# Attention matrices loaded one stage ahead, x measured at its last update, and the second attention's rotary step moved behind the fourth tile's maxima

**Profiler page.** The page is one execution under the profiler, slowest core; times in us unless marked ns, Lnnn a source line. Parts: engine busy times, 40 slices in busy tenths (PEclk is TensorE's granted clock), DMA queues, the critical chain, the costliest instruction groups (busy, mean ns, idle before and its releaser), DMA issues. The chain is left out here.

```text
span 2987.5 us, 35806 instructions
## 1 busy us (share of the span) xinstructions
PE 2063.6 (69%) x9194; PEld 1213.8 (41%) x9194; DVE 1755.8 (59%) x6288; ACT 1321.0 (44%) x3567; POOL 1105.6 (37%) x1198
## 2 busy tenths in 40 slices
PE   4657752576777667717677658576488978888767
PEld 3536631333333333303333236354254545445345
DVE  4354447877778777887877433544455454554353
ACT  1121118787777787817778211122033333333421
POOL 0002212677757675735757700000233233233100
PEclk9857755555556555655565578687677968878778
DMA  2021111111111111101110100101221222121011
GB/s 76 0 99 59 59 60 39 34 34 34 41 41 45 38 34 47 44 1 38 43 46 21 70 25 0 22 0 67 60 73 55 66 68 66 48 73 55 19 34 44
DMA packets 106093, 132.97 MB, mean 45 GB/s; under 512 B 45480, under 2 KB 45608, under 8 KB 104976
## 3 DMA queue, kind: packets, MB, share of 16 engines
q1 hardware_dynamic: 105872, 130.61, 14.9%
HBM read 90.28 MB, written 40.24 MB: 44 GB/s over the span
## 5 line engine op out<-in xcount | busy, mean ns | idle before, releaser
L2022 ACT ACTIVATE at0l_sgn<-at0l_rest,at0l_state 128x256 bf16<-128x256 f32 (+2 forms) x648 | 390.3, 607 | 29.9 <-DVE at0l_state L2176 16.1
L1936 PE MATMUL at0l_turned<-at0l_q_stack,at0l_k_stack 50*128 50x512 f32 (+3 forms) x512 | 284.4, 555 | 138.2 <-DVEq L2353 71.1
L1281 DVE CUSTOM_DVE_ANT_0 at1l_s<-at1l_s,at1l_causal 128x128 f32<-128x128 f32 (+3 forms) x512 | 241.3, 516 | 163.6 <-PE at1l_s L1043 158.2
L1917 PE MATMUL at0l_s<-at0l_k_new,at0l_q_new 48*128 48x128 f32 (+3 forms) x512 | 218.5, 600 | 164.5 <-DVE at0l_top L2131 145.6
L2022 ACT ACTIVATE at0l_sgn<-x,at0l_state 128x256 bf16<-128x256 f32 (+2 forms) x504 | 303.6, 606 | 39.2 <-DMA at0l_state<-at_guess_far 24.0
L1175 ACT ACTIVATE at1l_prob<-at1l_turned 128x512 f32<-128x512 f32 (+1 forms) x384 | 180.8, 523 | 258.7 <-PE at1l_turned L1057 258.0
L2036 ACT ACTIVATE at0l_prob<-at0l_turned 128x512 f32<-128x512 f32 (+1 forms) x384 | 183.7, 514 | 230.8 <-PE at0l_turned L1943 228.3
L2084 POOL TENSOR_TENSOR at0l_below<-at0l_rest,at0l_above 128x256 f32<-128x256 f32 (+2 forms) x216 | 195.0, 912 | 230.8 <-DVE at0l_above L2208 230.6
L2096 POOL TENSOR_SCALAR at0l_drop<-at0l_rest,at0l_thr 128x256 bf16<-128x256 f32 (+2 forms) x216 | 264.0, 1238 | 29.8 <-DVE at0l_thr L2235 29.8
L2214 DVE MAX8 at0l_next<-at0l_below 128x8 f32<-128x256 f32 (+2 forms) x384 | 211.2, 553 | 25.8 <-POOL at0l_below L2084 25.8
L2084 POOL TENSOR_TENSOR at0l_below<-x,at0l_above 128x256 f32<-128x256 f32 (+1 forms) x168 | 151.4, 912 | 200.5 <-DVE at0l_above L2208 200.3
(11 more groups left out here) (596 smaller groups left out, 4648.8 us busy)
## 6 DMA issues: line engine op xcount, KB each, us to landing
at1l_qk_far<-at1l_roped SPq DMA_DIRECT2D x32, 512.0 KB, 3.0
at0l_q_new<-at_qk_far SPq DMA_DIRECT2D x192, 64.0 KB, 2.2
at0l_q_stack<-at_qk_far SPq DMA_DIRECT2D x192, 64.0 KB
at1l_q_stack<-at1l_qk_far SPq DMA_DIRECT2D x192, 64.0 KB, 2.3
at1l_k_stack<-at1l_qk_far SPq DMA_DIRECT2D x192, 64.0 KB, 2.2
at_qk_far<-at0p_roped SPq DMA_DIRECT2D x20, 512.0 KB, 2.8
at0l_k_new<-at_qk_far SPq DMA_DIRECT2D x192, 32.0 KB, 1.8
at0l_k_stack<-at_qk_far SPq DMA_DIRECT2D x192, 32.0 KB
```

Of the source, the lines that this page charges most:

```text
L1281: dve.tensor_tensor_reduce(s[k % 3][:, 0:w], s[k % 3][:, 0:w], causal[:, S - w:S], 1.0, 3 * NEG, ALU.add, ALU.max, top[:, p // 2 % 2, j, q ...
L1917: last = pe.matmul(s[b][:, 0:w], q_new[row:row + STACKED, 2 * (u % 2) + pair % 2, t * P:w], k_new[row:row + STACKED, u % 2, 0:w], start=Tr ...
L1936: pe.matmul(bank[:, at:at + (TB - key) * P], k_st[row:row + ROWS, u % 2, key * P:(key + 1) * P], q_st[row:row + ROWS, 2 * (u % 2) + pair % ...
L2022: act.activation(sgn[:, n % 3, 0:w], kept_scores(g, h, t), ACT.Sign, scale=-1.0, bias=state[g % 2][:, MID, col:col + 1], accum_out=signs[: ...
```

**Timings so far.**

| | before |
|---|---|
| median of 3 runs | 2988.25 us |
| profiled execution, its own time | 2989.23 us |
| its span | 2987.5 us |
| TensorE busy | 2063.6 us (69%) |
| VectorE busy | 1755.8 us (59%) |
| ScalarE busy | 1321.0 us (44%) |
| GpSimd busy | 1105.6 us (37%) |
| mean granted TensorE clock | 0.682 of full |
| loop of the second attention, 2100 to 2800 us: TensorE, VectorE busy | 573.07, 357.09 us |
| `bn_stats` in at0's weight stage, first and last start | 172.6, 181.5 us |
| `bn_stats` in at1's weight stage, first and last start | 2054.4, 2063.4 us |

**Task.**

```python
x = L0_attn_hidden_states
x = x + 0.5 * _L0_ffn_ref(_layernorm(x, axis=-1), L0_ffn_W, L0_ffn_b, L0_ffn_A, L0_ffn_Bmat, L0_ffn_LiMEs)
x = x + _L0_attn_ref(_layernorm(x, axis=-1), L0_attn_Wq, L0_attn_Wk, L0_attn_Wv, L0_attn_Wo)
x = x + 0.5 * _L0_ffn_ref(_layernorm(x, axis=-1), L0_ffn_W, L0_ffn_b, L0_ffn_A, L0_ffn_Bmat, L0_ffn_LiMEs)
x = x + 0.5 * _L1_ffn_ref(_layernorm(x, axis=-1), L1_ffn_W_base, L1_ffn_b_base, L1_ffn_lora_A, L1_ffn_lora_B, L1_ffn_router_W, L1_ffn_router_b, L1_ffn_domain_prior, L1_ffn_active)
x = x + _L1_attn_ref(_layernorm(x, axis=-1), L1_attn_wq, L1_attn_wk, L1_attn_wv, L1_attn_wo)
x = x + 0.5 * _L1_ffn_ref(_layernorm(x, axis=-1), L1_ffn_W_base, L1_ffn_b_base, L1_ffn_lora_A, L1_ffn_lora_B, L1_ffn_router_W, L1_ffn_router_b, L1_ffn_domain_prior, L1_ffn_active)
```

```python
q, k, v = (proj(wq), proj(wk), proj(wv))
q = _apply_rope(q, sin, cos)          # x * cos + rotated x * sin
k = _apply_rope(k, sin, cos)
scores = jnp.einsum('bnth,bnsh->bnts', q, k) * (1.0 / math.sqrt(h))
scores = jnp.where(causal, scores, -jnp.inf)
attn = jax.nn.softmax(scores, axis=-1)
out = jnp.einsum('bnts,bnsh->bnth', attn, v)
return jnp.einsum('btc,dc->btd', out, wo)
```

**Change tried.** A new object `Early` holds room for all four matrices of an attention. Their loads are issued by the sync engine in the loop (f1a) or in the route stage (f0a) ahead of the attention, and the attention's weight stage no longer loads. The `bn_stats` of a tile of x is issued, behind a drain, where the tile gets its last value: in the route stage, in f1a's loop, and in the second attention's out projection; the statistics buffer is now kept for the whole kernel. The weight stages of both attentions and of the ffn of the second kind only gather. The ffn of the first kind measures as before. In the second attention, `begin_rope` is called at q == 3, behind `row_max(p, 3)`, and no longer at q == 2.

```diff
@@ -129,17 +129,35 @@
+class Early:
+    def __init__(self, st, matrices):
+        self.matrices = matrices
+        self.raw = st.sb("raw_w", [P, 4, KT, D])
+        self.loaded = [st.sem(f"w_loaded{j}") for j in range(4)]
+def load_early(sp, early):
+    for j, (matrix, n_out) in enumerate(early.matrices):
+        sp.dma_start(early.raw[:, j, 0:n_out // P, :], matrix.rearrange("(a p) i -> p a i", p=P))\
+          .then_inc(early.loaded[j], 16)
 class Weights:
-    def __init__(self, nc, st, ident, x, ln, jobs):
+    def __init__(self, nc, st, ident, x, ln, jobs, early=None):
         self.ident, self.x, self.ln, self.jobs = ident, x, ln, jobs
-        self.raw = st.sb("raw_w", [P, 2, KT, D])
+        if early:
+            self.raw, self.loaded = early.raw, early.loaded
+        else:
+            self.raw = st.sb("raw_w", [P, 2, KT, D])
+            self.loaded = [st.sem("w_loaded0"), st.sem("w_loaded1")]
         self.t = Ring2(st, "wt", len(jobs) * KT)
-        self.loaded = [st.sem("w_loaded0"), st.sem("w_loaded1")]
         self.raw_used = st.sem("raw_used")
         self.hi_ready = st.sem("hi_ready")
-        self.stats = st.sb("stats", [P, NT, 6])
+        self.stats = ln[2]
         self.ve = st.sb("ve", [P, NT])
         self.sd = st.sb("sd", [P, NT])
         self.var_ready = st.sem("var_ready")
@@ -155,16 +173,16 @@
 def turn_weights(pe, w):
-    t = w.t
+    t, slots = w.t, len(w.loaded)
     for j, (_, n_out, _, _) in enumerate(w.jobs):
-        pe.wait_ge(w.loaded[j % 2], 16 * (j // 2 + 1))
+        pe.wait_ge(w.loaded[j % slots], 16 * (j // slots + 1))
         for k in range(KT):
             step = j * KT + k
             if step >= 2:
                 pe.wait_ge(t.free[step % 2], step // 2)
             for a in range(n_out // P):
                 last = pe.transpose(t.bank[step % 2][:, a * P:(a + 1) * P],
-                                    w.raw[:, j % 2, a, k * P:(k + 1) * P], w.ident[:, :])
+                                    w.raw[:, j % slots, a, k * P:(k + 1) * P], w.ident[:, :])
             last.then_inc(t.ready, 1)
         pe.drain().then_inc(w.raw_used, 1)
@@ -215,14 +233,11 @@
     dve.reciprocal(w.ln[1][:, :], w.sd[:, :])
-def prepare_weights(nc, name, ident, x, ln, jobs):
+def prepare_weights(nc, name, ident, x, ln, jobs, early):
     with ExitStack() as ctx:
-        w = Weights(nc, Stage(nc, ctx, name), ident, x, ln, jobs)
+        w = Weights(nc, Stage(nc, ctx, name), ident, x, ln, jobs, early)
         block = ctx.enter_context(nc.Block())
-        @block.sync
-        def _(sp):
-            load_weights(sp, w)
         @block.tensor
         def _(pe):
@@ -235,7 +250,6 @@
         @block.vector
         def _(dve):
-            measure_tiles(dve, w, 0, NT)
             gather_moments(dve, w)
             split_weights(dve, w)
             invert_roots(dve, w)
@@ -246,7 +260,7 @@
     def __init__(self, st, x, ln, ident, t, xn):
         self.x, self.ident, self.t, self.xn = x, ident, t, xn
-        self.mv, self.rs = ln
+        self.mv, self.rs, _ = ln
         self.hi = st.sb("xT_hi", [P, KT, S], F32R)
         self.lo = st.sb("xT_lo", [P, KT, S], F32R)
         self.now = st.sb("now", [P, 2, TB])
@@ -458,7 +472,7 @@
             def _(dve):
                 dve.memset(raw[:, :], 0.0).then_inc(cleared, 1)
                 dve.memset(small[:, :, :], 0.0)
-                measure_tiles(dve, w, 0, 8)
+                gather_moments(dve, w)
                 split_weights(dve, w)
                 dve.drain()
                 dve.wait_ge(loaded, 16 * 11)
@@ -472,14 +486,11 @@
                 dve.tensor_tensor(sel[:, :, :], act_f[:, :].unsqueeze(2).broadcast_to([P, E_ACT, R1]),
                                   consts[:, 8:8 + R1].unsqueeze(1).broadcast_to([P, E_ACT, R1]), ALU.mult)\
                    .then_inc(vec, 1)
-                measure_tiles(dve, w, 8, 12)
                 dve.wait_ge(turned, 1)
                 dve.tensor_copy(lora_bT[:, :], bank[:, :]).then_inc(vec, 1)
-                measure_tiles(dve, w, 12, NT)
                 dve.wait_ge(turned, 2)
                 dve.tensor_scalar(prior[:, :], bank2[:, 164:168], 1e-12, None, ALU.add).then_inc(vec, 1)
                 dve.tensor_copy(small[:, :, 0:36], bank2[:, 0:160].rearrange("p (k c) -> p k c", c=40)[:, :, 0:36])
-                gather_moments(dve, w)
                 dve.wait_ge(built, 1)
                 dve.tensor_tensor(extra["logit_bias"][:, :], bank2[:, 160:164], prior_log[:, :], ALU.add)
                 dve.drain()
@@ -513,7 +524,7 @@
                              in1=rest[:, :], op0=ALU.mult, op1=ALU.add)
-def ffn_loop(nc, name, kind, x, ln, ident, w_hi, w_lo, small_hi, small_lo, stack, extra):
+def ffn_loop(nc, name, kind, x, ln, ident, w_hi, w_lo, small_hi, small_lo, stack, extra, early=None):
     n_small = 48 if kind == 0 else 36
@@ -665,15 +676,24 @@
                     dve.drain().then_inc(left_ready, TB)
                 if not last:
                     norm.vector_norm(dve, i, 1)
+                measured = kind == 1 and out is None
                 for k in range(TB):
                     dve.wait_ge(h_ready, i * TB + k + 1)
                     dve.scalar_tensor_tensor(out=x[:, TB * i + k, :], in0=h[k][:, :], scalar=0.5,
                                              in1=x[:, TB * i + k, :], op0=ALU.mult, op1=ALU.add)\
                        .then_inc(h_free, 1)
+                    if measured:
+                        dve.drain()
+                        dve.bn_stats(ln[2][:, TB * i + k, :], x[:, TB * i + k, :])
             with dve.Fori(0, B - 1) as i:
                 batch(i, last=False)
             batch(B - 1, last=True)
+        if early:
+            @block.sync
+            def _(sp):
+                load_early(sp, early)
         if kind == 1 and out is not None:
             @block.sync
@@ -685,7 +705,7 @@
                 sp.wait_ge(stored, 16 * B)
-def ffn0_route(nc, name, x, ident, stack, extra):
+def ffn0_route(nc, name, x, ln, ident, stack, extra, early=None):
     with ExitStack() as ctx:
@@ -830,10 +850,18 @@
                 dve.wait_ge(*h.at_ready(0, n))
                 dve.scalar_tensor_tensor(out=x[:, n, :], in0=h.bank[n % 2][:, :], scalar=0.5, in1=x[:, n, :],
                                          op0=ALU.mult, op1=ALU.add).then_inc(h.free[n % 2], 1)
-def attention(nc, name, x, ln, ident, a):
+                dve.drain()
+                dve.bn_stats(ln[2][:, n, :], x[:, n, :])
+        if early:
+            @block.sync
+            def _(sp):
+                load_early(sp, early)
+def attention(nc, name, x, ln, ident, a, ahead):
     names = ("Wq", "Wk", "Wv", "Wo")
     wq, wk, wv, wo = (a["L0_attn_" + n] for n in names)
     qk_far = nc.dram_tensor(f"{name}_qk_far", (5 * B, 2, P, S), F32, kind="Internal").ap()
@@ -848,21 +876,28 @@
             wq_s = (sp.sb("wq_hi", [P, KT, D], F32R), sp.sb("wq_lo", [P, KT, D], F32R))
             wk_s = (sp.sb("wk_hi", [P, KT, P], F32R), sp.sb("wk_lo", [P, KT, P], F32R))
             wv_s = (sp.sb("wv_hi", [P, KT, P], F32R), sp.sb("wv_lo", [P, KT, P], F32R))
-            prepare_weights(nc, name + "w", ident, x, ln, [(wq, D, *wq_s), (wk, P, *wk_s), (wv, P, *wv_s),
-                                                           (wo, D, wo_s, None)])
+            with ExitStack() as soon:
+                early = Early(Stage(nc, soon, name + "e"), [(wq, D), (wk, P), (wv, P), (wo, D)])
+                ahead(early)
+                prepare_weights(nc, name + "w", ident, x, ln, [(wq, D, *wq_s), (wk, P, *wk_s), (wv, P, *wv_s),
+                                                               (wo, D, wo_s, None)], early)
             select_project(nc, name + "p", x, ln, ident, a, wq_s, wk_s, wv_s, v_ones, qk_far, guess_far, x_far)
         select_attention_loop(nc, name + "l", x, ident, a, v_ones, wo_s, qk_far, guess_far, x_far)
-def causal_attention(nc, name, x, ln, ident, a):
+def causal_attention(nc, name, x, ln, ident, a, ahead):
     wq, wk, wv, wo = (a["L1_attn_" + n] for n in ("wq", "wk", "wv", "wo"))
     with ExitStack() as ctx:
         st = Stage(nc, ctx, name)
         wq_s, wk_s, wv_s = ((st.sb(n + "_hi", [P, KT, D], F32R), st.sb(n + "_lo", [P, KT, D], F32R))
                             for n in ("wq", "wk", "wv"))
         wo_s = st.sb("wo", [P, KT, D])
-        prepare_weights(nc, name + "w", ident, x, ln, [(wq, D, *wq_s), (wk, D, *wk_s), (wv, D, *wv_s),
-                                                       (wo, D, wo_s, None)])
+        with ExitStack() as soon:
+            early = Early(Stage(nc, soon, name + "e"), [(wq, D), (wk, D), (wv, D), (wo, D)])
+            ahead(early)
+            prepare_weights(nc, name + "w", ident, x, ln, [(wq, D, *wq_s), (wk, D, *wk_s), (wv, D, *wv_s),
+                                                           (wo, D, wo_s, None)], early)
         causal_attention_loop(nc, name + "l", x, ln, ident, a, wq_s, wk_s, wv_s, wo_s)
@@ -1270,7 +1305,7 @@
```

(21 more changed lines are left out.)

**Predicted.** The prediction took chains of waits between engines, not one engine's throughput, as the bound. It summed 2988 - 22 + 2 + 12 + 11 + 4 + 20 to about 3015 us, range 2978 to 3034.

**After the run.** New time over old: 1.0092, so slower.

The changed kernel takes 3021.7 us (median of 5 runs, 3014.79 to 3024.63) beside 2993.88 us for the kernel before in 5 runs (2983.99 to 3001.87): a ratio of 1.0092, 95% interval 1.0065 to 1.0118. The profiled execution took 3024.63 us, its span is 3021.4 us, 33.9 us longer than the span before.

A forecast was written before the change was run, and what follows sets the result against it.

The forecast's parts named there:

- the largest term, the rotary step: Second attention: TensorE's wait shrinks about 0.7 us, but the stall moves and grows, 0.65 us for each of 30 events, +20 us.
- the term for f1a's loop: Ahead of the second attention, four measurements stand ahead of each batch's split: about 2.7 us times 4, 11 us.
- the one for the second attention's out projections: Measuring x in the second attention's out projections exposes 3 to 5 us more, 4 in the sum.
- The strongest way to over 1% slower: Later rotary steps also delay far write and stack loads, over 1 us per event: 3028 us; slower by over 1% 0.38.
- The other rival: At the rotary steps only the shorter first wait counts: 30 times 0.7 us gained, about 2972 us; no chance of its own.
- The weight stages: Both attentions' weight stages: together about 22 us gone, less 1 to 2 us for two added semaphore clears with barriers.
- the two route stages: VectorE idles only 0.33 us beside each update, so each of 16 tiles takes about 0.35 us longer: 11 to 12 us for both.

**Why the prediction was right.**

The forecast was 3015 us, slower but within 1%; measured were 3021.7 us beside 2993.88 us, 27.8 us more, where the sum had said 27. The interval of the ratio (1.0065 to 1.0118) reaches past 1%, so "within 1%" holds for the middle of it and not for all. The direction held, and so did the largest term, the rotary step, by its size and by the order of work behind it. That the sum came out within 1 us is luck in part: the term for f1a's loop was too small by 7 us, the one for the second attention's out projections too large by 3 us or more, a wait for GpSimd was missing, and one stretch that nobody changed became shorter.

**The main cause is the rotary step's new place.** The prediction said that moving it behind the fourth tile's maxima would shrink TensorE's one wait but leave VectorE idle until the fourth scores, and put the rotary step ahead of the next pair's first maxima, 20 us in all for 30 steps. With the step alone moved back, the changed kernel took 3001.63 us, 20.1 us less; with the step alone moved in the kernel before, it took 3015.66 us beside 2995.43 us, 20.2 us more. From the first to the last score, TensorE's idle time rose from 102 to 122 us in the changed kernel, at nearly the same busy time (562.0 and 563.6 us) and granted clock (0.78 and 0.79). With the step put back it was 110 us, and the same matmuls were busy for 9 us less than in the changed kernel. So waiting is most of the loss, but a single profile doesn't fix its share to better than 8 us.

**The factors were not those of the prediction.** It took 0.65 us for each of 30 steps. In the timelines 8 of the 30 steps, those followed by the projection of v, show neither wait in either kernel. At a step of q, a wait of 1.76 us became waits of 0.80 and 1.35 us, 0.4 us more. At most steps of k, waits of 1.76 and 0.54 us became 0.80 and 2.75 us, 1.25 us more. All waits for maxima together rose from 80.6 to 96.1 us. The steps of k cost more because VectorE splits the maxima of two pairs there, ahead of the next pair's first ones, and a cast of 128x16 numbers in it takes 1.24 us and not 0.51 us. At all 15 steps of k in each of the five kernels with the step behind the maxima it takes 1.22 to 1.28 us and ends within 0.05 us of GpSimd's multiplication of the rotary step (1.26 us); at pairs without a rotary step of k it takes 0.17 to 0.24 us. By these rows the new place also makes GpSimd start its part just ahead of that cast, which then ends only when GpSimd's instruction does. I estimate 0.7 us for each of the 11 steps of k that show a wait, about 8 of the 20 us. No run keeps the two apart.

**Why the order matters.** TensorE issues the projection, then the products of an earlier pair (the old scores), then the fourth tile's scores; when VectorE took the projection first, TensorE waited only for the fourth maxima. Taken in the other order, VectorE idles 0.6 us until the fourth scores are there, and the same 1.5 us then delay the next pair's first maxima. Moving TensorE's projection behind the fourth scores as well took out that idling and the 0.80 us wait, and left the other at 1.30 us. That kernel took 3007.27 us, 14 us less than the changed one, of which 8 us lie between the first and the last score. I had expected 40 to 50 us, with the second wait under 0.5 us. The code gives a reason that no run tests: with the projection last in its pair, no old scores stand between it and the next pair's scores, so TensorE comes to the bank sooner and stands as long as before. TensorE's idle time fell by 20 us, and 12 us of it were taken back by the same matmuls at a granted clock of 0.76 and not 0.79. Whether a lower clock follows from this order by itself, or from where the pauses fell in that execution, is open.

**Later loads were a small part.** The strongest way to over 1% slower was that later rotary steps delay the stacks, the arrays of q and k that TensorE takes its scores from and that are loaded back from device memory. Between the first and the last score TensorE's waits for them are 1.0 us before and 3.6 us after. Its waits for the row maxima, which are written out and loaded into the same arrays, went from 8.9 to 10.9 us. With the rotary step alone moved they were 4.6 and 17.1 us. So the rival is not nothing: 5 us of the 20 in the changed kernel, 12 us in the other, in one profile each. It stayed below what would have led to 3028 us. The other rival, that only the shorter first wait counts, had 2972 us (2974 by its own terms); the first wait did shrink, by 1.0 us, but the second outweighed it.

**The weight stages gave what was said.** The prediction had 22 us gone, less 1 to 2 us. At0's stage went from 29.1 to 16.9 us and at1's from 32.7 to 21.7 us, 23.2 us together. It also said that VectorE's 9.59 us of measuring was the gate. With the early loads alone the kernel took 2991.76 us beside 2991.32 us, no difference: TensorE began 5.7 us sooner into at0's stage and then stood 9.80 us for VectorE.

**The measuring came back elsewhere, and in f1a's loop by more than said.** In the two route stages a tile went from 1.02 to 1.38 us, so 16 tiles and the last measurement cost about 6 us in each, 12 us, as predicted. In f1a's loop the term was 2.7 us a batch, 11 us; the loop grew by 17.8 us, 4.4 us a batch. This is the term that was mis-sized. Its parts show at a boundary: VectorE is at its four tiles for 5.9 and not 2.5 us, since each update and each measurement, with a drain between, no longer follow their own kind back to back (one pair takes 1.47 us, where an update takes 0.62 us and a measurement 0.60 us), and TensorE, which stood 4.38 and not 1.07 us, then ran its transposes at a granted clock of 0.50 (1.2 GHz) and not 0.95, 0.7 us longer. Over the whole loop TensorE was busy for 87.1 and not 82.4 us with the same matmuls, at a granted clock of 0.81 and not 0.89. The Trainium skill, page "TensorE: Matmul & The Clock Gate", section "Part 1: The HAM clock gate", says that the throttled clock is the default and that activity releases it; by that rule a longer pause can cost twice, and the transposes here agree (0.95 after a wait of 1.07 us, 0.50 after 4.38 us), though the clock fell a little later in the kernel before too. Something has to order the measurement behind the update: the Trainium skill, page "VectorE: DVE Perf Modes", section "The DRAIN you can't avoid", says that the flush between two VectorE operations does not make it safe for the second to read what the first wrote. The kernel uses a drain for it, and no run here tried it without.

Two runs bear out the place as the cause. With f1a's measurements put back into the attention's weight stage, the kernel took 3013.66 us, 8.0 us less: the loop fell to 103.5 us and the weight stage rose to 31.9 us. With all of them kept in the loop but taken one batch later, ahead of a wait that VectorE has anyway, TensorE's wait was 1.07 us again and the loop took 105.4 us.

**The out projections cost less than said.** They were to expose 3 to 5 us. The stretch behind the last score did grow by 4.3 us, from 52.8 to 57.1 us, but it is as long without measurements: 56.4 us with only the rotary step moved and 57.0 us with only the loads moved. Of the five kernels that measure there, three take 53.6 us (the rotary step put back, the projection moved too, f1a measured one batch later) and two 57.1 to 57.2 us. The same 195 matmuls were busy for 41.3 us at a granted clock of 0.81 in the short cases and for 45.2 to 45.9 us at 0.70 to 0.73 in the long ones. What the measurements add is 0.8 us (53.6 against 52.8 us), the last one alone; the other 3.5 us are TensorE's slower clock, in a stretch whose work is the same, and what decides between the two is open.

**What the sum lacked.** In the first route stage VectorE waits for GpSimd's all-reduce across partitions 6.35 us and no longer 2.87 us, a loss of 3.5 us. It shows in each of the six kernels that load the matrices in that stage (5.3 to 6.35 us) and in neither that does not (2.9 and 2.8 us); in the second route stage, where nothing is loaded, all have 2.7 to 3.3 us. So it goes with the loads. The reduction's own row is 0.37 us in each; it begins later. In the changed kernel it starts at 143.24 us, after the DMA engines were busy throughout from 136 to 142 us (share 0.98 to 1.04, none before the change), and in all six within about 1 us of the landing of the last matrix. By what way the loads hold it, no run tells. Against it stand 3.6 us less in the rest of the first attention, which nobody changed. That stretch lies between 1554.9 and 1562.3 us in the five kernels with moved measurements and between 1565.5 and 1566.3 us in the three without, with one profile each. The difference is TensorE's: the same 4368 matmuls were busy for 1015.9 to 1025.8 us in the five and for 1029.4 to 1030.2 us in the three. Why is open.

**What to carry to other kernels.**

Where one engine takes work from another through a few banks, moving an item behind the next one on the consumer alone swaps one wait for two. Taking both in the same order removes one of them; the other stays as long as the item stands ahead of results that the producer needs at once. Look also at what the moved item sets off on a third engine, and what that runs beside. A measurement beside a load costs only what it outlasts the load by: before moving it to where its input is made, look whether that engine has idle time there, and put it behind the work that others wait for, ahead of a wait that exists anyway (here a batch later, 14 us). And a prefetch pays only when what else gates the stage's first result goes with it: alone it gave nothing, with it 23 us. Last, before a few microseconds are put down to an edit, compare the stretch in kernels that lack the edit: here 3.5 us behind the last score were there without it.

**What the runs showed of the hardware that I had not expected.**

A GpSimd all-reduce across partitions held VectorE 5.3 to 6.35 us where four matrices were being loaded in the same stage, and 2.7 to 3.3 us where none were. A VectorE cast of 128x16 numbers that takes 0.17 to 0.24 us at other pairs took 1.24 us when it started 0.05 us behind a GpSimd multiplication of 128x512 (1.26 us), and ended with it. Idle time regained on TensorE is not all time regained: with the projection moved too, idle fell from 122 to 102 us over the scores of the second attention while busy time rose from 563.6 to 576.0 us for the same matmuls, at a granted clock of 0.76 against 0.79.
